# Time mix of a four-layer megakernel: recurrence in pairs of steps, side work by a table of slots

## What was changed

Two steps become a pair. A bank of products now holds 2 x 512 elements over two PSUM banks; there are two of them. Column 0 of each half is filled with the initial state, and the decay is zero there, so one scan over 1024 elements runs both recurrences. States are shifted by one column with it, and ScalarE's copies of first columns go away. VectorE does the product of a pair, the copy of two first columns and the scan of the same pair, then the side work of the slot (eight slots to a tile). The side work stands in tables of slots, one for each engine. One bank in place of two serves the side work read by ScalarE. The reciprocals of both norms leave VectorE: ScalarE makes the inverse root by Ln and Exp. The product of k and r moves from VectorE to GpSimd. The output product sums two tiles in PSUM before x is updated, so x is updated half as often.

```diff
...
-    states = [sb(f"states{i}", [P, T + 1]) for i in range(8)]
-
-    LAG = 3
-    RING, KV = 2, 3
-    KV_SLOT = [0, 1, 2] * 20 + [0, 1, 0, 2]
-    KV_BACK = [next(d for d in range(1, STEPS) if KV_SLOT[i - d] == KV_SLOT[i]) for i in range(STEPS)]
-    dve_bank = [ps(f"dve_bank{i}", [P, T]) for i in range(RING)]
-    act_bank = [ps(f"act_bank{i}", [P, T]) for i in range(RING)]
-    kv_bank = [ps(f"kv_bank{i}", [P, T]) for i in range(KV)]
+    bonus = sb("bonus", [P, 2, T])
+    att, og, gstd = sb("att", [P, T]), sb("og", [P, 2, T]), sb("gstd", [P, T])
+    states = [sb(f"states{i}", [P, 2, T]) for i in range(4)]
+
+    PAIRS = RS // 2
+    dve_bank = [ps(f"dve_bank{i}", [P, T]) for i in range(2)]
+    act_bank = ps("act_bank", [P, T])
+    kv_bank = [ps(f"kv_bank{i}", [P, 2, T]) for i in range(2)]
...
+                  "lora0", "lora1", "dec"]
+    PE_AT = [
+        [["v", "mixg3"], ["k"], ["gmean", "lmean"], ["r"], ["gvar", "w"], ["bonus", "lvar"], ["g"], ["out0", "out1"]],
+        [["v", "out2"], ["k"], ["out3", "gmean"], ["r"], ["gvar", "w"], ["bonus", "lora0"], ["g"], ["lora1"]],
+        [["v", "mixw0", "mixv0"], ["k", "mixw1", "mixv1"], ["gmean", "mixw2", "mixv2"], ["r", "mixw3", "mixv3"],
+         ["gvar", "w", "mixk0", "mixr0"], ["bonus", "mixk1", "mixr1"], ["g", "mixk2", "mixr2"],
+         ["mixk3", "mixr3", "dec"]],
+        [["v", "out0"], ["out1", "out2"], ["k", "gmean"], ["out3", "w"], ["gvar", "r"], ["g"], ["bonus", "mixg0"],
+         ["mixg1", "mixg2"]]]
+    DVE_AT = [
+        [["mixg1", "mixg2"], ["mixg3"], ["att"], ["gmean", "lmean"], [], ["gscale"], ["bonus", "gated"],
+         ["lscale0", "lscale1"]],
+        [["out0", "out1", "lscale2", "lscale3"], ["out2", "sx"], ["att", "lin0"], ["out3", "gmean", "lin1"],
+         ["lin2", "lin3"], ["gscale"], ["bonus", "gated"], []],
+        [[], ["mixw0", "mixv0"], ["att", "mixw1", "mixv1", "gmean"], ["mixw2", "mixv2"], ["mixw3", "mixv3"],
+         ["mixk0", "mixr0", "bonus", "gscale"], ["mixk1", "mixr1", "gated"], ["mixk2", "mixr2"]],
+        [["mixk3", "mixr3"], ["out0"], ["att", "out1", "out2"], ["gmean"], ["out3"], ["gscale"], ["gated"],
+         ["bonus", "mixg0"]]]
+    ACT_AT = [
+        ["v", "k", "gmean", "r", "lmean", "gvar", "w", "lvar", "g", "lscale0", "lscale1"],
+        ["lscale2", "lscale3", "v", "k", "gmean", "r", "gvar", "w", "lora0", "g", "lora1"],
+        ["v", "k", "gmean", "r", "gvar", "w", "g", "dec"],
+        ["v", "k", "gmean", "w", "gvar", "r", "g"]]
...
+        def replicate(b, ft, p):
+
+            n = (b * FT + ft) * PAIRS + p
+            if p == 0:
...
+            wait(pe, scan_done, n - 1)
+            for i in range(2):
+                j = 2 * p + i
+                mm = nc.tensor.matmul(kv_bank[p % 2][:, i, 1:T], rep[:, j % 4, :], v_st[:, ft % 2, j // 4, 0:T - 1],
+                                      start=True, stop=True)
+            mm.then_inc(kv_full, 1)
...
                 mt = int(name[3])
                 pe.wait_ge(gated, n + 1)
-                nc.tensor.matmul(dve_take()[:], W[:, 4, ft, mt * P:(mt + 1) * P], og[:], start=True, stop=True)\
-                    .then_inc(dve_full, 1)
+                bank = dve_take(name, ft)
+                for i in range(2):
+                    mm = nc.tensor.matmul(bank[:], W[:, 4, ft - 1 + i, mt * P:(mt + 1) * P], og[:, i],
+                                          start=i == 0, stop=i == 1)
+                mm.then_inc(dve_full, 1)
+                if mt == FT - 1:
+                    pe.wait_ge(dve_full, base[0] + n_dve[0])
+                    pe.sem_inc(outs_done, 1)
             if name == "lmean":
-                bank = dve_take()
...
-        def outer(b, ft, j):
-
-            n = (b * FT + ft) * RS + j
-            if j == 0:
+        def outer(b, ft, p):
+
+            n = (b * FT + ft) * PAIRS + p
+            if p == 0:
                 dve.wait_ge(made["k"], b * FT + ft + 1)
             dve.wait_ge(kv_full, n + 1)
-            bank = kv_bank[KV_SLOT[ft * RS + j]]
-            nc.vector.tensor_tensor(bank[:], k[:, ft % 2], bank[:], ALU.mult).then_inc(kv_made, 1)
-
-        def scan(b, ft, j):
-
-            n = (b * FT + ft) * RS + j
-            if j == 0:
+            rows = kv_bank[p % 2][:, :, 1:T]
+            nc.vector.tensor_tensor(rows, k[:, ft % 2, 0:T - 1].unsqueeze(1).broadcast_to([P, 2, T - 1]), rows, ALU.mult)\
+                .then_inc(kv_made, 1)
+            at = ft * RS + 2 * p
+            nc.vector.tensor_copy(kv_bank[p % 2][:, :, 0], state0[:, b, at:at + 2]).then_inc(kv_made, 1)
+
+        def scan(b, ft, p):
+
+            n = (b * FT + ft) * PAIRS + p
+            if p == 0:
                 dve.wait_ge(exp_done, b * FT + ft + 1)
-            dve.wait_ge(kv_made, n + 1)
-            dve.wait_ge(init_done, n + 1)
-            nc.vector.tensor_tensor_scan(states[j % 8][:, 1:T + 1], w[:, ft % 2], kv_bank[KV_SLOT[ft * RS + j]][:],
-                                         states[j % 8][:, 0:1],
+            dve.wait_ge(kv_made, 2 * n + 2)
+            wait(dve, red_done, (b * FT + ft) * 4 + p // 2 - 1)
+            nc.vector.tensor_tensor_scan(states[p % 4][:].rearrange("p i t -> p (i t)"),
+                                         w[:, ft % 2].rearrange("p i t -> p (i t)"),
+                                         kv_bank[p % 2][:].rearrange("p i t -> p (i t)"), 0.0,
                                          ALU.mult, ALU.add).then_inc(scan_done, 1)
...
-            if name == "rku":
-                dve.wait_ge(made["k"], n + 1)
-                dve.wait_ge(made["r"], n + 1)
-                dve.wait_ge(att_done, n + 2)
-                nc.vector.scalar_tensor_tensor(out=bonus[:], in0=k[:, ft % 2], scalar=c("bonus", ft), in1=r[:, ft % 2],
-                                               op0=ALU.mult, op1=ALU.mult).then_inc(rku_done, 1)
+                nc.vector.tensor_tensor(att[:], out_bank[:], bonus[:, ft % 2], ALU.add).then_inc(att_done, 1)
             if name == "bonus":
                 dve.wait_ge(made["v"], n + 1)
-                nc.vector.tensor_tensor(bonus[:], full()[:], v[:], ALU.mult).then_inc(dve_free, 1)
+                nc.vector.tensor_tensor(bonus[:, ft % 2], full(name, ft)[:], v[:], ALU.mult).then_inc(dve_free, 1)
...
                 freed()
                 dve.sem_inc(gcentred, 1)
-            if name[:4] == "grec":
-                half = slice(int(name[4]) * T // 2, (int(name[4]) + 1) * T // 2)
+            if name == "gscale":
                 dve.wait_ge(gstd_done, n + 1)
-                nc.vector.reciprocal(gstd[:, half], gstd[:, half]).then_inc(grstd_done, 1)
-            if name == "gscale":
-                dve.wait_ge(grstd_done, 2 * n + 2)
                 nc.vector.scalar_tensor_tensor(out=att[:], in0=att[:], scalar=c("gn_w", ft), in1=gstd[:],
                                                op0=ALU.mult, op1=ALU.mult).then_inc(gscaled, 1)
+            if name == "gated":
                 dve.wait_ge(gscaled, n + 1)
...
+        def one(part, b):
+            if part == "middle":
+                base[0] = FIRST + (b - 1) * PER_DVE
+            if part == "last":
+                base[0] = FIRST + (B - 2) * PER_DVE
+            if part in ("middle", "last"):
+                n_dve[0] = 0
+            for ft in range(FT):
+                for p in range(PAIRS):
+                    if part != "front":
+                        if p + 1 < PAIRS:
+                            outer(b, ft, p + 1)
+                        elif not (part == "last" and ft == FT - 1):
+                            outer(*after(b, ft), 0)
+                    if part != "front":
+                        if p + 1 < PAIRS:
+                            scan(b, ft, p + 1)
+                        elif not (part == "last" and ft == FT - 1):
+                            scan(*after(b, ft), 0)
+                    for name in DVE_AT[ft][p]:
+                        if kept(name, ft, part):
+                            if part == "front" and name == "mixw0":
+                                head_sums()
+                            extra(name, *target(name, b, ft))
+            if part == "front":
+                dve.wait_ge(loaded_late, LATE)
+                outer(0, 0, 0)
+                scan(0, 0, 0)
...
+        def root(dst, done):
+
+            nc.scalar.activation(dst[:], full()[:], ACT.Ln, bias=eps_t[:]).then_inc(act_free, 1)
+            freed()
+            nc.scalar.activation(dst[:], dst[:], ACT.Exp, scale=-0.5).then_inc(done, 1)
...
             if name == "w":
-                wait(act, scan_done, (n - 1) * RS)
-                nc.scalar.activation(w[:, ft % 2], full()[:], ACT.Exp, bias=c("decay", ft)).then_inc(act_free, 1)
+                wait(act, scan_done, (n - 1) * PAIRS)
+                last = w[:, ft % 2, 1, 1:T]
+                nc.scalar.activation(last, full()[:, 0:T - 1], ACT.Exp, bias=c("decay", ft)).then_inc(act_free, 1)
                 freed(made["w"])
```

(313 more changed lines are left out.)

267 lines of the change are left out of this document (110 added, 157 removed).

## What the kernel has to compute

```python
xa = _ln(x, ln1_w, ln1_b)
sx = shift(xa) - xa                        # previous token minus this one
xxx = tanh((xa + sx * maa_x) @ maa_w1)     # five low-rank mixes
xk, xw, xv, xr, xg = xa + sx * (maa_stack + xxx @ maa_w2)
w = exp(-exp(time_decay + tanh(xw @ td_w1) @ td_w2))
r, k, v, g = xr @ Wr.T, xk @ Wk.T, xv @ Wv.T, silu(xg @ Wg.T)
# for each token t, in every one of 32 heads (a state of 16 x 16):
a = k_t[:, None] * v_t[None, :]
out_t = r_t @ (u * a + s)
s = a + w_t[:, None] * s
# then
og = groupnorm(out) * gn_w + gn_b
x1 = x + (og * g) @ Wo.T
```

## Baseline

| | before |
|---|---|
| time, median of three | 4932.25 us |
| the profiled execution: time | 4932.09 us |
| the profiled execution: span of the core | 4930.4 us |
| busy over the span: TensorE, VectorE, ScalarE, GpSimd | 81%, 68%, 31%, 36% |
| mean granted TensorE clock | 0.915 |
| loads of the first time mix issued | from 1386.80 us |
| loads of the stage behind it issued | from 2325.09 us |

### Profiler output for the unedited kernel

The page is one execution under the profiler, slowest core; times in us unless marked ns, Lnnn a source line. Parts: engine busy times, 40 slices in busy tenths (PEclk is TensorE's granted clock), DMA queues, the critical chain, the costliest instruction groups (busy, mean ns, idle before and its releaser), DMA issues. The chain is left out here.

```text
span 4930.4 us, 53834 instructions
## 1 busy us (share of the span) xinstructions
PE 3985.6 (81%) x16610; PEld 1794.6 (36%) x16610; DVE 3336.2 (68%) x4187; ACT 1511.0 (31%) x2168; POOL 1754.0 (36%) x1151
## 2 busy tenths in 40 slices
PE   6998989689977778776765998988986777777668
PEld 2333333267732222221542333333332222222236
DVE  4767676343248888887655777676773888888854
ACT  1323332321112222221312545454452222222232
POOL 1655665510024545453530000000000554545544
PEclk8999999899989999998887999999998998999879
DMA  3111111100020000001033231313201000000000
GB/s 125 50 36 62 34 50 37 69 13 0 1 77 23 16 15 15 15 23 52 17 118 56 54 77 40 74 29 82 50 12 70 23 15 19 19 15 15 15 35 26
DMA packets 73979, 193.96 MB, mean 39 GB/s; under 512 B 11888, under 2 KB 34160, under 8 KB 67440
## 3 DMA queue, kind: packets, MB, share of 16 engines
q1 hardware_dynamic: 69680, 165.57, 12.1%
q0 software_dynamic: 4032, 25.17, 1.5%
HBM read 147.05 MB, written 42.99 MB: 39 GB/s over the span
## 5 line engine op out<-in xcount | busy, mean ns | idle before, releaser
L2356 DVE TENSOR_REDUCE gq_mx<-gq_dve_bank 128x1 f32<-128x512 f32 x1024 | 658.6, 686 | 137.2 <-PE gq_dve_bank L2136 103.1
L2531 ACT ACTIVATE gq_probs<-gq_score 128x1024 f32<-128x1024 f32 x512 | 506.6, 1023 | 507.2 <-PE gq_score L2154 504.7
L1530 POOL TENSOR_TENSOR at_total<-at_total,at_probs 128x1024 f32<-128x1024 f32 x192 | 449.6, 2375 | 68.6 <-ACT at_probs L1490 68.6
L663 POOL TENSOR_TENSOR L1tm_states<-L1tm_states,L1tm_r 128x512 f32<-128x512 f32 x256 | 332.2, 1300 | 324.4 <-DVE L1tm_states L397 323.4
L663 POOL TENSOR_TENSOR L3tm_states<-L3tm_states,L3tm_r 128x512 f32<-128x512 f32 x256 | 332.2, 1300 | 324.3 <-DVE L3tm_states L397 323.2
L1490 ACT ACTIVATE at_probs<-at_score 128x1024 f32<-128x1024 f32 x256 | 250.8, 1022 | 589.6 <-PE at_score L1202 539.3
L2136 PE MATMUL gq_dve_bank<-gq_k_st,gq_q_st 48*128 48x512 f32 x1024 | 258.0, 500 | 125.9 <-DVE gq_mx L2356 98.2
L1371 DVE TENSOR_REDUCE at_mx<-at_dve_bank 128x1 f32<-128x512 f32 x512 | 316.2, 682 | 46.9 <-PE at_dve_bank L1185 44.9
L397 DVE TENSOR_TENSOR_SCAN L3tm_states<-L3tm_w,L3tm_states,L3tm_kv_bank 128x512 f32<-128x512 f32 x256 | 324.9, 1269 | 4.0 <-ACT L3tm_w L568 3.9
L397 DVE TENSOR_TENSOR_SCAN L1tm_states<-L1tm_w,L1tm_states,L1tm_kv_bank 128x512 f32<-128x512 f32 x256 | 324.8, 1269 | 4.0 <-ACT L1tm_w L568 3.9
L2040 POOL CAST gq_q_hi<-gq_qf 128x512 fp32r<-128x512 f32 x16 | 9.8, 610 | 820.1 <-DVEq L2343 820.1
(11 more groups left out here) (402 smaller groups left out, 7933.0 us busy)
## 6 DMA issues: line engine op xcount, KB each, us to landing
at_k_st<-k_parts SPq DMA_DIRECT2D x48, 256.0 KB, 4.5
gq_q_st<-q_parts SPq DMA_DIRECT2D x96, 128.0 KB, 4.3
at_ctxT<-context SPq DMA_DIRECT2D x4, 2048.0 KB, 7.4
k_parts<-at_k_part SPq DMA_DIRECT2D x16, 512.0 KB, 2.6
L1tm_v_st<-v_parts SPq DMA_DIRECT2D x16, 512.0 KB, 3.4
L1cm_mask_b<-L_mask SPq DMA_DIRECT2D x4, 2048.0 KB, 7.2
gq_ctxT<-context POOLq DMA_DIRECT2D x4, 2048.0 KB, 9.5
gq_mask<-L_mask POOLq DMA_DIRECT2D x16, 512.0 KB, 5.3
```

The source lines that it names most:

```text
L663: nc.gpsimd.tensor_tensor(at, at, r[:, ft % 2], ALU.mult).then_inc(rs_done, 1)
L1530: nc.gpsimd.tensor_tensor(heads, probs[unit][:] if kt == 1 else heads, probs[i % 4][:], ALU.add)\
L2356: nc.vector.tensor_reduce(mx[:, h, qt, half:half + 1], full(base)[:], AX_X, ALU.max).then_inc(dve_free, 1)
L2531: nc.scalar.activation(probs[i % 4][:], score[unit][:], ACT.Exp).then_inc(score_free, 1)
```

## Timing with the edit

The kernel needs nearly the same time, 0.24% less.

The changed kernel takes 4920.6 us (median of 20 runs) beside 4931.15 us for the kernel before on the same chip: a ratio of 0.9976, 95% interval 0.9968 to 0.9983. That is 10.5 us, or 0.24%, faster, where about 200 us had been forecast. In the profiled executions the first time mix, from the issue of its loads to that of the next stage's, shrinks from 938.3 to 935.3 us and the second from 940.5 to 931.9 us.

The account below looks back on a forecast made before the run. VectorE was taken to bound the kernel. Per time mix, -96 - 14 + 32 - 10 - 20 = -108 us; two, with a little lost at start and end, about -200 us: 4732 us, 8 in 10 between 4630 and 4880.

Parts of the forecast that it names:

- VectorE sets the pace: Steady part of the first time mix: VectorE, busy 732.92 of 875 us, bounds the kernel ahead of TensorE with 654.42.
- Side work that leaves VectorE: In a time mix, 96 us of reciprocals, x updates and k times r leave VectorE, plus about 14 us of layer-norm reciprocals.
- Pairing itself: VectorE's scans and products in pairs: +32 us a time mix for waiting scans, about 10 us saved on starts.
- The saving on starts: VectorE's paired scans and products: the same sums as now less one start each, about 10 us saved a time mix.
- the 32 us charged: VectorE's scans wait behind their own product and first-column copy: 0.25 us a pair, 128 pairs, +32 us a time mix.
- Waits: VectorE's waits for replicated rows: about 20 of 80.1 us a time mix go, as rows are replicated two slots ahead.
- a way to lose the gain: TensorE's and VectorE's waits chain: 256 slots lose over 0.8 us, say 1.1, giving +80, 5012 us; slower 0.16.

## Afterwards

### Why the prediction was wrong

The forecast was 4732 us, with 4630 to 4880 as its range; the kernel takes 4920.6. That it is faster than before at all, by 10.5 us, is luck: in the steady part of the first time mix 98 us less work on VectorE stand against 95 us more idle time.

- VectorE sets the pace, so its work counts: right. In the two runs told below, which took the new waits away and kept the rest, VectorE's busy time in the first time mix was 86 and 92 us under that of the kernel before, and the whole program, with its two time mixes, was 198 and 207 us faster.
- Side work that leaves VectorE, 110 us a time mix: right in size, 109 us. The updates of x fell from 42.4 to 21.5 us in the first time mix, and the reciprocals (55.1 us in the group norm, 13.8 in the layer norm) and the product of k and r (19.6 us) are gone.
- Pairing itself, forecast to cost 22 us a time mix (32 us for scans that wait for their own product and copy, less 10 us saved on starts): the sign was wrong. VectorE's time under products, copies and scans, overlaps counted once, fell by 16 us, from 470.9 to 455.0. The saving on starts was the mis-sized term. A scan over 1024 elements takes 2287 ns where two over 512 took 2538, and a product 1218 where two took 1364: 51 us over 128 pairs. Of that, some 35 us went to the copies (154 ns each) and to the lost overlap, near the 32 us charged.
- A cost that the forecast left out: three other groups of VectorE grew by 24 us in all, from 27.4 to 51.2, beside a GpSimd with longer instructions. They are the scalings and the copies of the layer norm and the sums for the low-rank mixes; that GpSimd is the cause is not shown.
- In all, VectorE's busy time fell by 98 us in the steady part of the first time mix, where the forecast's terms other than waits come to 88. That these agree is in part luck: pairing came out 38 us better, and the cost left out took 24 us back.
- Waits: this step failed. The forecast took 20 of 80.1 us of VectorE's waits for replicated rows off, and put waits for any other resource that the new order holds at nothing. The waits for rows did fall, to 10.2 us. But VectorE now scans a pair one slot earlier, while the reduce that frees the state buffer for it kept its slot on TensorE, behind side work. Ahead of 48 of the 64 scans that can wait for it VectorE did: 154.7 us in the first time mix and 150.5 us in the second, where no scan of the kernel before lists such a wait.

That is the main cause, shown twice. With eight state buffers instead of four (three weights kept, to make room) the kernel took 4733.19 us against 4924.69 us for its control with four. With four buffers and nothing but the reduce issued one slot earlier on TensorE it took 4723.66 us, and 0.9 us of that wait was left. So a gain of about 200 us was there, and the place of the reduce in TensorE's order hid it. That both times lie beside the forecast of 4732 us is partly luck, as its terms missed in both directions: in these two runs 53 and 57 us of the waits for rows were gone, not 20, while VectorE's other idle time grew by 38 and 53 us.

The forecast also named a way to lose the gain: with one ScalarE bank and strictly ordered tables the waits of TensorE and VectorE chain, at over 0.8 us a slot. Half of it happened. VectorE did wait behind TensorE's fixed order, and its idle time in the steady part rose by 95 us, 0.74 us for each of the 128 slots. But what it waited for was the ring of state buffers. The single ScalarE bank is a smaller matter: ahead of one product alone (the one for w) TensorE waited 26.0 us for it, but also 20.7 us with eight buffers and 18.8 us with the early reduce, and the gain came all the same.

The lower TensorE clock of the changed kernel (0.86 in the steady part, 0.91 before) lengthened the waits, but doesn't explain them. In one wait of 7.78 us before a scan, TensorE's product for r came behind 1.84 us of idle time, ran at a granted clock of 0.62 and took 5.89 us; the product for k at 1663.54 us, at 1.00, took 3.60. In the steady part TensorE was busy 41 us longer than with eight buffers, while that part was 99 us longer. In both runs without the wait the clock was back at 0.89 to 0.90 with no edit to TensorE's products, so it looks like a consequence of the waits; no run holds the clock and changes the order, so its own share is not shown.

### What to carry to other kernels

When one engine's instruction moves ahead of its old place, list everything that it needs there, its output buffer as much as its inputs, and ask in which slot of the other engine's order each of these is released. A ring of buffers that had a slot of slack has none after the producer moves one slot ahead, and the release has to move with it; here three changed lines of TensorE's order were worth 197 us. Busy time that is taken off the pacing engine shows as time only if its idle time doesn't grow: compare the two windows before believing in a saving.

### What the runs showed of the hardware

A scan's time is not in proportion to its length: 512 elements took 1269 ns and 1024 took 2287, so 1.99 ns for each further element and some 250 ns once (an estimate worked out from the two, which also differ in where the first state comes from).

VectorE and GpSimd seem to hold each other up. These two rows of the changed kernel give VectorE's and GpSimd's instructions of one moment:

```profile
1753.36 3.48 DVE L504 SCALAR_TENSOR_TENSOR L1tm_xa<-L1tm_xa,L1tm_vec,L1tm_std 128x512 f32<-128x512 f32 x2
```

```profile
1753.52 2.77 POOL L709 TENSOR_TENSOR L1tm_states<-L1tm_states,L1tm_r 128x1024 f32<-128x1024 f32 x1 [4.39 <-DVE L1tm_states L459]
```

Two scalings with all their tensors in SBUF take 3.48 us, where one alone has a median of 0.74: they end 0.55 us after GpSimd's product does, so one of them seems to have stood still meanwhile. Over the first time mix this group rose from 12.9 to 21.2 us. No run takes GpSimd's product away, so the cause is read from the overlap in time. The Trainium skill's page "SBUF — State Buffer", section "Who interferes with whom", says that the port pair which VectorE and GpSimd share is an exclusive lock; the trace agrees, with these 3.48 us.

The inverse root by Ln and Exp costs two table loads of 1283 ns each time: 19 ahead of Ln and 19 ahead of its Exp in the steady part of the first time mix. The Trainium skill's page "ScalarE: Activation LUTs", section "Table sets: the hidden batching unit", says that a set exists which holds both, so that ln and then exp need one load; here two loads came each time, and the measurement decides. ScalarE, busy for 200.74 of 872 us, has room for them, but they are not free: VectorE waited 6.9 us for the group norm's inverse root in the changed kernel, and 16.6 us with the reduce one slot earlier.
